# Upper halves of the feed-forward's inner chunks made by VectorE instead of ScalarE

### What does this kernel compute?

```python
o = gdn_recurrence(q, k, v, alpha, beta).reshape(b, t, H * V) @ Wo
x = x + o
h = layernorm(x, ln2_w, ln2_b)
x = x + (jax.nn.gelu(h @ W1 + b1, approximate=False) @ W2 + b2)
```

### What was edited?

VectorE makes the upper half of each chunk as a copy with a change of type, one chunk in front of the lower half. ACT makes only the gelu, and no longer waits for the matmul of the unit before (y_ready); that wait goes to VectorE, which now is the one that writes `at_h`.

```diff
             def feed(u):
-                act.wait_ge(y_ready, ONE + u)
                 for f in range(FC):
                     n = u * FC + f
                     act.wait_ge(a_ready, ONE + n + 1)
@@
                     nc.scalar.activation(a_s[f % 2][:], m.ps[:, f % BANKS, 0:UT], ACT.Gelu, scale=1.0 / WS,
                                          bias=m.b1[:, f:f + 1]).then_inc(a_act, 1)
-                    act.wait_ge(a_act, ONE + n + 1)
-                    nc.scalar.activation(at_h[:, f, :], a_s[f % 2][:], ACT.Copy).then_inc(a_hi, 1)
@@
             def feed(u):
-                for f in range(FC):
-                    dve.wait_ge(a_hi, ONE + u * FC + f + 1)
-                    nc.vector.tensor_tensor(at_l[:, f, :], a_s[f % 2][:], at_h[:, f, :], ALU.subtract).then_inc(a_lo, 1)
+                for f in range(FC + 1):
+                    if f < FC:
+                        dve.wait_ge(a_act, ONE + u * FC + f + 1)
+                        if f == 0:
+                            dve.wait_ge(y_ready, ONE + u)
+                        nc.vector.tensor_copy(at_h[:, f, :], a_s[f % 2][:]).then_inc(a_hi, 1)
+                    if f >= 1:
+                        dve.wait_ge(a_hi, ONE + u * FC + f)
+                        nc.vector.tensor_tensor(at_l[:, f - 1, :], a_s[(f - 1) % 2][:], at_h[:, f - 1, :], ALU.subtract).then_inc(a_lo, 1)
```

### Where does the old version spend its time?

One profiled execution on the slowest core, in us unless ns is written; L12 is line 12 of the kernel. 1 busy time (PEld: TensorE's weight loads), 2 busy tenths in 40 slices (PEclk: granted clock), 3 DMA queues, 4 the chain that ended last, 5 costly groups with the idle time before them and its releaser, 6 DMA issues. The chain is left out here.

```text
span 1343.5 us, 24880 instructions
## 1 busy us (share of the span) xinstructions
PE 999.6 (74%) x8476; PEld 727.3 (54%) x8477; DVE 819.5 (61%) x2046; ACT 559.8 (42%) x1018; POOL 511.0 (38%) x363
## 2 busy tenths in 40 slices
PE   2666999888796889999641199999911549999970
PEld 2664665544685777778541056666611526666650
DVE  2885249897587878446578934444457764444435
ACT  2434888766455435663267433333301113333320
POOL 4442042734745263232147634444305014444420
PEclk9897999988797889899855599999965569999995
DMA  6330132131101001000056311111141101111117
GB/s 209 115 123 1 25 82 65 32 98 49 50 11 31 11 1 31 11 11 1 1 170 185 99 44 59 55 58 55 47 120 50 54 20 55 55 56 57 55 50 200
DMA packets 69809, 84.09 MB, mean 63 GB/s; under 512 B 47584, under 2 KB 52384, under 8 KB 69216
## 3 DMA queue, kind: packets, MB, share of 16 engines
q1 hardware_dynamic: 58016, 47.87, 12.4%
q0 software_dynamic: 8256, 22.56, 5.4%
q10 hardware_dynamic: 3456, 12.58, 3.1%
HBM read 56.45 MB, written 26.53 MB: 62 GB/s over the span
## 5 line engine op out<-in xcount | busy, mean ns | idle before, releaser
L1136 POOL DMA_INDIRECT y_d<-e_ys,e_target x86 | 85.1, 989 | 233.5 <-DVE e_ys L1461 233.5
L1321 ACT ACTIVATE e_gt_h<-ps 128x512 f16<-128x512 f32 x86 | 51.4, 597 | 226.6 <-PE ps L1224 226.6
L1214 PE MATMUL ps<-experts_hi,e_xt_h 128*128 x344 | 131.9, 383 | 0.7 <-ACT e_xt_h L1312 0.5
L1214 PE MATMUL ps<-experts_hi,e_xt_l 128*128 x344 | 131.9, 383 | 0.0
L1214 PE MATMUL ps<-experts_lo,e_xt_h 128*128 x344 | 131.6, 383 | 0.0
L1449 DVE SCALAR_TENSOR_TENSOR e_raw<-ps,e_raw 128x512 f32<-128x512 f32 x86 | 59.5, 691 | 108.9 <-PE ps L1214 108.9
L714 POOL TENSOR_TENSOR wall_lo<-g_qks,wall_hi 108x512 f16<-108x512 f32 (+1 forms) x48 | 76.7, 1608 | 109.8 <-ACT wall_hi L608 109.5
L1127 POOL DMA_INDIRECT e_raw<-zn_d,e_token x86 | 84.4, 982 | 82.4 <-DVE e_target L1428 56.8
L1453 DVE TENSOR_TENSOR e_gt_l<-ps,e_gt_h 128x512 f16<-128x512 f32 x86 | 59.5, 691 | 66.6 <-ACT e_gt_h L1321 66.6
L1234 PE MATMUL ps<-experts_hi,e_gt_h 128*128 x344 | 93.8, 273 | 3.1 <-DVE e_gt_l L1453 3.1
L1234 PE MATMUL ps<-experts_hi,e_gt_l 128*128 x344 | 93.8, 273 | 0.0
(11 more groups left out here) (243 smaller groups left out, 3128.8 us busy)
## 6 DMA issues: line engine op xcount, KB each, us to landing
e_raw<-experts_dram ACTq DMA_DIRECT2D x24, 512.0 KB, 3.7
e_wide<-y_d SPq DMA_DIRECT2D x16, 576.0 KB, 4.7
t_xin<-x_dram SPq DMA_DIRECT2D x8, 864.0 KB, 5.9
t_piece<-wall_dram SPq DMA_DIRECT2D x8, 768.0 KB, 4.3
gram_d<-g_gsb SPq DMA_DIRECT2D x128, 40.5 KB
g_gram<-gram_d SPq DMA_DIRECT2D x4, 1296.0 KB, 5.8
zn_d<-e_wide SPq DMA_DIRECT2D x16, 288.0 KB, 2.6
w_d<-g_w_out SPq DMA_DIRECT2D x4, 648.0 KB, 3.1
```

The costliest lines, as they stand in the source:

```text
L1136: nc.gpsimd.indirect_dma_start(m.y_d, bass.IndirectOffsetOnAxis(ap=target[:, q:q + 1], axis=0), ys[q % 2][:], None).then_inc(scattered[q % ...
L1214: last = nc.tensor.matmul(m.ps[:, 2 * p + c, :], x, w[:, bass.ds(e * (KD * FE) + k * FE, FE)], start=(n == 0), stop=(n == 3 * KD - 1))
```

### How long did it take before?

| what | before |
|---|---|
| median of 3 runs | 1348.14 us (1346.42 to 1352.91) |
| the profiled execution, its own time | 1345.24 us |
| span of the profiled execution | 1343.5 us |
| TensorE matmul (PE) busy | 999.6 us (74%) |
| VectorE (DVE) busy | 819.5 us (61%) |
| ScalarE (ACT) busy | 559.8 us (42%) |
| GpSimd (POOL) busy | 511.0 us (38%) |
| 370 to 670 us of the span: PE, DVE, ACT, POOL busy | 261.31, 200.72, 145.37, 110.66 us |

### What happened to the run time?

The kernel now needs 0.75% more time.

The changed kernel took 1358.76 us (median of 6 runs, 1358.01 to 1360.43), the kernel before 1347.88 us beside it. The ratio is 1.0075, with a 95% interval of 1.0062 to 1.0089: 0.75% slower, 10.9 us. The profiled execution took 1358.01 us, with a span of 1355.9 us.

What follows compares the result with a forecast made beforehand. The prediction took VectorE's leaving the feed to bound units with a solve: four such units (5.2 us), the last unit (1.3 us) and small gelu waits (1 us) gave 7.5 us, so 1341 us, range 1334 to 1348 us.

Steps and rivals of the forecast that it cites:

- VectorE's departure from the feed is what counts: In units with a solve, the residual and second norm come forward when VectorE leaves the feed earlier; four units, 5.2 us.
- the copy takes about 302 ns and the subtraction 458 ns: VectorE's work for each chunk in the feed: 0.76 us together, less where neighbours overlap.
- the added 64 copies thus fit in the old idle time: VectorE's added copies, 19.3 us, fit in the 35.6 us it idled in front of 64 subtractions.
- VectorE leaves a unit's feed about 1.3 us earlier: Eight chunks in the feed take 6.1 us or less, against 6.5 us plus 0.44 us before; overlap counted in.
- The sum of 7.5 us: Total gain: four units with a solve 5.2 us, the last unit 1.3 us, small waits for gelu 1 us.
- nearly nothing comes of the units without a solve: In units without a solve TensorE is the limit, so the change gains nearly nothing there.
- the last unit gains 1.3 us: In the last unit the second matmul waits for the last chunk directly, so the earlier chunk gains 1.3 us.
- The slower way that was named: VectorE can't use its idle time; copies lengthen four units by 8 x 0.30 us each: 1358 us; slower by over 0.5%: 0.08.

### Why was the prediction wrong?

The prediction was 1341 us, faster; the kernel became 10.9 us slower, 1358.76 us against 1347.88. The main cause is one: the order of VectorE's instructions together with two gelu buffers made a closed ring of waits in which gelu, copy and subtraction run one after the other, 1.305 us for a chunk where it was 0.865 us. This is shown by opening the ring in two ways that leave all the work in place: a third buffer gave 1331.86 us, and the old two buffers with copy and subtraction of the same chunk together gave 1334.78 us. A third buffer in the kernel before changed nothing (1347.71 us against 1348.23).

In what follows the feed is the work of ACT and VectorE on the eight chunks of a unit, and the solve is the slice of the triangular solve that VectorE has behind its feed in units 0 to 3 of the eight.

- **That VectorE's departure from the feed is what counts, in the units with a solve behind it: right.** In the unit read, VectorE left the feed 6.01 us later in the span than before (477.21, 471.20 us) and the residual behind the solve began 6.01 us later too (490.76, 484.75); the norm's wait for GpSimd stayed at 5.64 us. From each of the units 0 to 3 to the next, the kernel lost 2.18, 2.69, 0.20 and 1.82 us; in the units without a solve 0.82, 0.67 and -0.03 us.
- **That the copy takes about 302 ns and the subtraction 458 ns: right.** They took 310 and 451 ns.
- **That "the added 64 copies thus fit in the old idle time", 0.76 us or less for a chunk: wrong, and this is the step that failed.** It added up VectorE's busy time and took for granted that a gelu would always be there. The idle 35.6 us in front of VectorE's instructions was not used up by the copies; it stood unchanged at 35.6 us, now in front of the copies, and ACT got 36.5 us of waits for VectorE that it had not had. The sum was that of an open pipeline; the pace of this one is a loop: gelu 0.50, copy until the subtraction may start 0.22, subtraction 0.45, and 0.13 for the two hand-overs. The loop could be read from the diff alone: gelu f waits for subtraction f-2, subtraction f-2 stands behind copy f-1, and copy f, next in VectorE's order, waits for gelu f.
- **That VectorE leaves a unit's feed about 1.3 us earlier: wrong here, right for the other order.** In the unit read, the feed became 2.17 us longer (7.63 to 9.80 us). With copy and subtraction of one chunk together it became 1.29 us shorter, 6.34 us; with three buffers 1.71 us shorter, 5.92 us.
- **The sum of 7.5 us from four units with a solve, the last unit and some small waits: too small even with the ring open.** With the third buffer 16.4 us were gained between the medians and 11.8 us between the two profiled executions. In these, the units with a solve gave 7.9 us where 5.2 was forecast. The shorter feed was 5.2 us of it; another 2.5 us came because the first gelu of each unit was sooner, which the sum did not have. ACT's load of the gelu's table no longer waited for TensorE's first W1 product; in the kernel before it had waited 2.6 us over these four units. Why it no longer waits was not tested by a run of its own.
- **That nearly nothing comes of the units without a solve: wrong with the ring open.** With the third buffer they gave 4.1 us, and that goes with TensorE's granted clock. From unit to unit its mean was 0.93, 0.95 and 0.94 before and 1.00, 0.95 and 0.99 with the third buffer, and the gain was 2.28, 0.23 and 1.56 us.
- **That the last unit gains 1.3 us, since its W2 products wait for the last chunk: the size right by luck.** That they wait for it held: in the changed kernel the last subtraction ended 2.8 us later in the unit, and the W2 products with it. With the third buffer the unit gained 1.2 us, but its last subtraction ended 0.5 us later than before; what gained was that the W2 products ran at full clock from the start, 7.75 us instead of 9.43 us.
- **The slower way that was named, 1358 us: the right time for a different reason.** It had VectorE unable to use its idle time because it came late or because GpSimd was held off by the copies, at 8 x 0.30 us in each of four units. VectorE was not late: in front of 60 of 64 copies it was idle. And in the unit read GpSimd had nothing to do during the feed: it was idle for 15.72 us until 478.78, and the last copy had begun at 476.17 and taken 0.31 us. That the figure agrees is chance: 8 x 0.30 = 2.4 us a unit stands near 2.17 us from the ring.

The Trainium skill, in "VectorE: DVE Perf Modes", section "Mode 2×_2P — use both read ports for one tensor", states that a float32 copy within SBUF can make two results a cycle, which a tensor_tensor cannot. The trace agrees: 310 ns for the copy of 288 elements and 451 to 458 ns for the subtraction, 141 to 148 ns apart. With the 0.96 GHz that this page of the Trainium skill gives as VectorE's clock, the estimate for the half of 288 elements that is saved is 150 ns.

Moving the copy to VectorE was sound, only its place in the order was not: with both buffers kept and copy and subtraction of one chunk put together, the kernel took 1334.78 us instead of 1358.76.

### What carries over to other kernels?

Before work is moved into an engine's idle time, write down the loop: which buffer does the producer wait for, behind which instruction does its release stand, and what must that instruction's engine do first. Here the consumer worked one chunk ahead, and that order needed one buffer more; the other way out was to keep the two steps of one chunk together. When two engines each show a wait for the other in every turn (here 0.63 and 0.80 us), look for a ring: its pace is the sum around the loop (1.305 us), and neither engine's busy time (0.67 us of a turn for VectorE, 0.50 us for ACT) gives it.

### What did the runs show of the hardware?

**A wait for the instruction just in front cost VectorE 0.13 us.** With the third buffer, where the copy runs a chunk in front and its result is long there, the subtraction begins 0.22 us after the start of the copy in front of it (464.31, 464.54), while that copy is still running. With copy and subtraction of the same chunk together it must wait for that very copy and begins 0.35 us after its start (464.25, 464.60), 0.04 us behind its end. Where no wait for a gelu came in between, a chunk took 0.58 us one way (464.54 to 465.12) and 0.715 us the other. Over a feed the third buffer's order came to 0.66 us, (467.18 - 463.23) / 6, as a part of that went on waits. The Trainium skill, in "VectorE: DVE Perf Modes", section "The DRAIN you can't avoid", states that eight copies took as long with a semaphore behind each as with one behind the last; a wait for the copy just in front was not free here, and for this kernel the measurement decides.

**The clock can pay back a part of a stall.** From unit 2 to 3 the changed kernel lost only 0.20 us, though its feed was 2.17 us longer. The stretches in front of that feed, kernel before, then changed (us, busy times of PE, PEld, DVE, ACT and POOL with counts, granted clock):

```profile
454.00:456.00 2.00, 1.72 (x21) 1.75 (x22) 1.96 (x6) 0.95 (x2) 0.00 (x0) 0.70 0.00 0
456.00:458.00 2.00, 1.89 (x24) 1.71 (x22) 1.72 (x9) 1.78 (x6) 0.86 (x1) 0.50 0.01 4
458.00:460.00 2.00, 1.86 (x24) 1.89 (x25) 1.54 (x4) 0.97 (x3) 0.00 (x0) 0.50 0.00 0
460.00:462.00 2.00, 2.00 (x22) 1.70 (x20) 1.26 (x3) 1.01 (x3) 0.00 (x0) 0.59 0.00 0
```

```profile
460.00:462.00 2.00, 2.00 (x24) 1.99 (x23) 1.88 (x10) 1.12 (x3) 0.00 (x0) 0.50 0.00 0
462.00:464.00 2.00, 1.63 (x24) 1.53 (x23) 1.45 (x4) 1.93 (x5) 0.86 (x1) 0.67 0.00 0
464.00:466.00 2.00, 2.00 (x40) 1.90 (x41) 1.92 (x6) 1.50 (x5) 0.00 (x0) 1.00 0.00 0
```

After TensorE's wait for the norm the granted clock was at half (1.2 GHz) in both. In the kernel before it stayed there through the mixing of the heads, some 6 us; in the changed kernel it was back at full (2.4 GHz) during the mixing, and the first gelu came 4.74 us after the lower half of the rows (462.67 to 467.41) where it had been 6.70 us (456.87 to 463.57). Of these 1.96 us, 0.65 us is the wait of ACT's table load that is gone, and 1.31 us is left for the clock. The kernel with the third buffer, without that wait either, bears this out: in the same unit its clock was at half during the mixing, and its first gelu came 6.07 us after the rows, 1.33 us later than in the changed kernel; in units 4 and 6, where its clock was 1.00 all through this stretch, it came after 4.74 us. Why the clock came back sooner or did not fall in one unit and not in others was not tested.
